# Criss-cross attention: the mixed tile laid out by channel block, row group, column and row, and a row mix on two 64-key tiles and then on four 32-key tiles

## The edit

`mixed` was channel, channel block, row, column; it becomes channel, channel block, row group, column, row in the group. Four rows of one column are then adjacent, and the input and the output of the second stage are handed over in the same order. The 96 keys of a row were cut in three parts of 32, each mixed by four matmuls on four tiles of 32 array rows, one for each row of x (48 float32 matmuls for a group). Now two parts of 64 keys are mixed for two rows at a time on two tiles of 64 array rows, first rows 0 and 1, then rows 2 and 3, and the last 32 keys of all four rows on four tiles of 32 (32 float32 matmuls for a group). GpSimd writes the scaled weights to a tile of their own, in two instructions. The rows of x arrive in two transfers each and not in one, the same bytes in all. The addition of a group is one instruction over four PSUM banks, with the row innermost, and no longer two over two banks each.

```diff
     free_at = kq_at + 4 * H * W
-    mixed = Place(nc, SBUF_BASE, kq_at).tensor("mixed", [P, KC, H, W])
+    mixed = Place(nc, SBUF_BASE, kq_at).tensor("mixed", [P, KC, GR, W, R])
     kq = Place(nc, kq_at, free_at).tensor("kq", [P, H * W])
...
     q_rows = [a.tensor(f"q_rows{i}", [P, TOK]) for i in range(QR)]
-    e_rows = [a.tensor(f"e_rows{i}", [W, PARTS, R, STRIP]) for i in range(GR)]
+    e_rows = [a.tensor(f"e_rows{i}", [W, R, L]) for i in range(GR)]
     idle = a.tensor("idle", [P, 512], BF16)
...
     xr = [c.tensor("xr0", [P, PARTS, C])]
-    e_in = [c.tensor(f"e_in{i}", [W, PARTS, R, STRIP]) for i in range(2)]
+    e_in = [c.tensor(f"e_in{i}", [W, R, L]) for i in range(2)]
+    p_rows = c.tensor("p_rows", [W, PARTS, P])
     pt_rows = c.tensor("pt_rows", [P, PARTS, W])
     xr.append(d.tensor("xr1", [P, PARTS, C]))
-    assert PARTS == S and PARTS * STRIP == W
+    assert PARTS == S and PARTS * STRIP == W and R == 4
+    UPPER, LOWER, REST = range(PARTS)
+    X_PART = {UPPER: 0, REST: 1, LOWER: 2}
     w_hi, w_lo, w_sum = [], [], []
...
     def mixed_col(i, s):
-        return mixed[:, :, :, i * S + s]
+        return mixed[:, :, :, i * S + s, :]
     def mixed_bank(s):
-        return bank[B_Z[s]][:, 0:KC * H].rearrange("c (k h) -> c k h", k=KC)
+        return bank[B_Z[s]][:, 0:KC * H].rearrange("c (k g r) -> c k g r", k=KC, r=R)
...
     def part(p, half, side):
-        rows = slice((2 * p + side) * R, (2 * p + side + 1) * R)
-        return mixed[:, half * KH:(half + 1) * KH, rows, :].rearrange("c k r w -> c k (r w)")
+        return mixed[:, half * KH:(half + 1) * KH, 2 * p + side, :, :].rearrange("c k w r -> c k (w r)")
     def part_lo(p, half, side):
-        rows = slice((2 * p + side) * R, (2 * p + side + 1) * R)
-        return mixed_lo[half][:, :, rows, :].rearrange("c k r w -> c k (r w)")
+        return mixed_lo[half][:, :, 2 * p + side, :, :].rearrange("c k w r -> c k (w r)")
     def operand(p, q):
...
         def keep_exps(g):
             sp.wait_ge(row_exps_made, g + 1)
-            sp.dma_start(e_scratch[g], e_rows[g][:, :, :, :].rearrange("w i r l -> w (i r l)")).then_inc(row_exps_kept, 16)
+            sp.dma_start(e_scratch[g], e_rows[g][:, :, :].rearrange("w r l -> w (r l)")).then_inc(row_exps_kept, 16)
         def load_w_v(k):
...
                     wait_col_mixed(W - XC + c)
-            sp.dma_start(xr[g % 2][r * STRIP:(r + 1) * STRIP, :, :], x[n].rearrange("(p i) c -> p i c", i=PARTS)).then_inc(
-                xr_loaded[g % 2], 16)
+            keys = x[n].rearrange("(j t) c -> j t c", t=PARTS)
+            even, odd = (slice((r % 2) * 2 * STRIP + at, (r % 2) * 2 * STRIP + at + STRIP) for at in (0, STRIP))
+            if r < 2:
+                sp.dma_start(xr[g % 2][even, 0:2, :], keys[:, 0:2, :]).then_inc(xr_loaded[g % 2], 16)
+                sp.dma_start(xr[g % 2][odd, 0, :], keys[:, 2, :]).then_inc(xr_loaded[g % 2], 16)
+            else:
+                sp.dma_start(xr[g % 2][even, 2, :], keys[:, 0, :]).then_inc(xr_loaded[g % 2], 16)
+                sp.dma_start(xr[g % 2][odd, 1:3, :], keys[:, 1:3, :]).then_inc(xr_loaded[g % 2], 16)
         def load_exps(g):
             if g >= 2:
-                sp.wait_ge(p_rows_turned, g - 1)
-            sp.dma_start(e_in[g % 2][:, :, :, :].rearrange("w i r l -> w (i r l)"), e_scratch[g]).then_inc(
+                sp.wait_ge(p_rows_made, 2 * (g - 1))
+            sp.dma_start(e_in[g % 2][:, :, :].rearrange("w r l -> w (r l)"), e_scratch[g]).then_inc(
                 e_in_loaded[g % 2], 16)
...
                 pool.wait_ge(factor_t_made, 1)
-            nc.gpsimd.tensor_tensor(e_in[g % 2][:, :, :, :], e_in[g % 2][:, :, :, :],
-                                    factor_t[:, g * R:(g + 1) * R].unsqueeze(1).unsqueeze(3).to_broadcast([W, PARTS, R, STRIP]),
+            else:
+                pool.wait_ge(p_rows_turned, g)
+            exps = e_in[g % 2][:, :, :].rearrange("w r (j t) -> w r t j", t=PARTS)
+            scale = factor_t[:, g * R:(g + 1) * R]
+            nc.gpsimd.tensor_tensor(p_rows[:, 0:2, :].rearrange("w p (r t j) -> w (p r) t j", r=2, t=2), exps[:, :, 0:PARTS:2, :],
+                                    scale.unsqueeze(2).unsqueeze(3).to_broadcast([W, R, 2, STRIP]), ALU.mult).then_inc(p_rows_made, 1)
+            nc.gpsimd.tensor_tensor(p_rows[:, 2, :].rearrange("w (b c j) -> w b c j", b=2, c=2),
+                                    exps[:, :, 1, :].rearrange("w (c b) j -> w b c j", b=2),
+                                    scale.rearrange("w (c b) -> w b c", b=2).unsqueeze(3).to_broadcast([W, 2, 2, STRIP]),
                                     ALU.mult).then_inc(p_rows_made, 1)
         def sum_operands(p):
...
                 normalise_rows(2 * p + 2)
+            sum_operands(p)
+            if p < PAIRS - 1:
                 normalise_rows(2 * p + 3)
-            sum_operands(p)
     def _(pe):
...
             else:
-                pe.wait_ge(row_added, 2 * g)
-            pe.wait_ge(xr_loaded[g % 2], (g // 2 + 1) * R * 16)
-            for i in range(PARTS):
+                pe.wait_ge(row_added, g)
+            pe.wait_ge(xr_loaded[g % 2], (g // 2 + 1) * R * 2 * 16)
+            for i, pair in ((UPPER, (0, 1)), (LOWER, (2, 3))):
                 for k in range(KC):
-                    for r in range(R):
-                        last = mix_part(g, r, i, k, slice(r * STRIP, (r + 1) * STRIP), i == PARTS - 1)
-                        if i == PARTS - 1 and k == KC - 1:
-                            last.then_inc(row_mixed[r], 1)
+                    for r in pair:
+                        mix_part(g, r, i, k, slice((r % 2) * 2 * STRIP, (r % 2 + 1) * 2 * STRIP), k == 0, False)
+            for k in range(KC):
+                for at, r in enumerate((0, 2, 1, 3)):
+                    last = mix_part(g, r, REST, k, slice(at * STRIP, (at + 1) * STRIP), False, True)
+                    if k == KC - 1:
+                        last.then_inc(row_mixed[r], 1)
         def turn_factor(i):
...
         def turn_p_rows(g):
-            pe.wait_ge(p_rows_made, g + 1)
+            pe.wait_ge(p_rows_made, 2 * (g + 1))
             if g == 0:
             else:
-                pe.wait_ge(row_added, 2 * (g - 1) + 1)
+                pe.wait_ge(row_added, g)
             for i in range(PARTS):
-                last = turn(bank[turned_bank(g)][:, i * W:(i + 1) * W], e_in[g % 2][:, i, :, :].rearrange("w r l -> w (r l)"), W)
+                last = turn(bank[turned_bank(g)][:, i * W:(i + 1) * W], p_rows[:, i, :], W)
             last.then_inc(p_rows_turned, 1)
         def turn_first_rows(i):
...
                 row = g * R + r
-                last = nc.scalar.activation(e_rows[g][:, :, r, :],
-                                            bank[A_S[g % len(A_S)]][0:W, r * L:(r + 1) * L].rearrange("w (l i) -> w i l", i=PARTS), ACT.Exp,
+                last = nc.scalar.activation(e_rows[g][:, r, :], bank[A_S[g % len(A_S)]][0:W, r * L:(r + 1) * L], ACT.Exp,
                                             bias=nmax_row[:, row:row + 1], accum_out=sum_row[:, row:row + 1])
...
             if q in (0, 1):
-                act.wait_ge(row_added, 4 * p + 2)
+                act.wait_ge(row_added, 2 * p + 1)
             elif q == 5:
-                act.wait_ge(row_added, 4 * p + 4)
+                act.wait_ge(row_added, 2 * p + 2)
             else:
...
-        def add_part(g, h, at):
-            for r in (2 * h, 2 * h + 1):
+        def add_part(g, at):
+            for r in range(R):
                 dve.wait_ge(row_mixed[r], g + 1)
-            rows = mixed[:, :, g * R + 2 * h:g * R + 2 * h + 2, at].rearrange("c k r w -> c r k w")
-            return nc.vector.tensor_tensor(rows, banks[2 + h][:, :, 0:KC * W].rearrange("c r (k w) -> c r k w", k=KC)[:, :, :, at],
-                                           rows, ALU.add)
+            sums = mixed[:, :, g, at, :]
+            return nc.vector.tensor_tensor(sums, row_banks[:, :, 0:KC * W].rearrange("c r (k w) -> c k w r", k=KC)[:, :, at, :], sums, ALU.add)
         def add_first_rows(i):
                     dve.wait_ge(col_kept[s], GC - 1)
-                for h in range(R // 2):
-                    add_part(0, h, slice(0, W - S))
+                add_part(0, slice(0, W - S))
...
                 dve.wait_ge(wv_lo_made, W_COUNT)
-            for h in range(R // 2):
-                add_part(g, h, slice(W - S if g == 0 else 0, W)).then_inc(row_added, 1)
+            add_part(g, slice(W - S if g == 0 else 0, W)).then_inc(row_added, 1)
         def split_low_half(p, i):
```

More of the change, by code:

```diff
@@ L57, in tensor, with criss_cross_attention @@
         return t
-def criss_cross_attention(nc, x, xt, w_kq_in, b_kq, w_v_in, b_v, gamma, out):
+def criss_cross_attention(nc, x, xt, xs, w_kq_in, b_kq, w_v_in, b_v, gamma, out):
     H, W, C = x.shape
@@ L155, in criss_cross_attention @@
     t1 = d.tensor("t1", [P, KH, TOK])
```

(28 more changed lines are left out.)

## What the kernel has to compute

```python
q, k, v = x @ Wq + bq, x @ Wk + bk, x @ Wv + bv          # 64, 64 and 512 channels
sv = einsum('bhwc,bgwc->bhwg', q, k) + NEG_INF on g == h   # column scores
sh = einsum('bhwc,bhuc->bhwu', q, k)                       # row scores
a = softmax(concatenate([sv, sh], -1))
y = einsum('bhwg,bgwc->bhwc', a[..., :96], v) + einsum('bhwu,bhuc->bhwc', a[..., 96:], v)
out = gamma * y + x
```

## Baseline

| | before |
|---|---|
| median of 3 runs | 468.64 us (468.25 to 470.75) |
| profiled execution | 472.18 us |
| its span, slowest core (core 2) | 470.4 us |
| spans of the 8 cores | 462.2 to 470.4 us |
| TensorE matmul busy | 449.7 us (96%) |
| VectorE busy | 371.4 us (79%) |
| ScalarE busy | 290.2 us (62%) |
| GpSimd busy | 153.4 us (33%) |
| DMA queue, share of 16 engines | 77.7% |
| chain of waits: TensorE / L737 / L724 | 90% / 15% / 15% |

### Profiler output for the unedited kernel

How to read it: one execution, slowest core, us unless ns; L and a number is a source line. 1 busy time by engine, 2 the same in 40 slices (tenths; PEclk the granted TensorE clock), 3 DMA queues, 4 the chain that set the end, 5 groups by cost and what they waited for, 6 DMA issues and landing times.

```text
span 470.4 us, 16598 instructions; the slowest of 8 cores (462.2 to 470.4 us)
## 1 busy us (share of the span) xinstructions
PE 449.7 (96%) x5762; PEld 412.6 (88%) x5762; DVE 371.4 (79%) x553; ACT 290.2 (62%) x764; POOL 153.4 (33%) x161
## 2 busy tenths in 40 slices
PE   8999999899989998899999999999999999899996
PEld 4799999578978886789999999999999999899985
DVE  3899999677858876569888878797878888768885
ACT  4589997879969998455535354436354363526361
POOL 6444443964425440214313131313223131313030
PEclk9999999999989998999999999999999999989999
DMA  7999996768856779776979887979888797858262
GB/s 206 313 310 328 303 282 224 159 160 200 211 151 195 220 198 233 187 232 180 261 191 282 167 299 171 294 177 281 196 254 237 220 261 192 261 128 275 62 227 102
DMA packets 40256, 103.84 MB, mean 221 GB/s; under 512 B 6384, under 2 KB 12272, under 8 KB 40176
## 3 DMA queue, kind: packets, MB, share of 16 engines
q1 hardware_dynamic: 40176, 102.79, 77.7%
HBM read 80.35 MB, written 22.41 MB: 218 GB/s over the span
## 4 chain that ended last, share of the span: by engine, by line
PE 90%; issue 4%; DVE 3%; POOL 2%; ACT 0%; DVEq 0%; ACTq 0%; POOLq 0%
PE banks L737 15%; PE banks L724 15%; PE banks L824 14%; PE banks L831 12%; PE banks L825 12%; PE banks L638 4%; PE banks L631 4%; PE banks L614 4%; PE banks L634 4%; PE banks L649 3%; PE banks L619 2%; PE banks L667 2%; POOL k_cols L566 1%; POOL q_cols L565 1%; DVE mixed L1201 1%
## 5 line engine op out<-in xcount | busy, mean ns | idle before, releaser
L824 PE MATMUL banks<-op_hi,w_hi 128*128 128x384 f32 x336 | 118.5, 353 | 2.4 <-DVE mixed L1201 1.5
L825 PE MATMUL banks<-op_hi,w_lo 128*128 128x384 f32 x336 | 114.1, 340 | 0.0
L962 ACT CAST op_hi<-mixed 128x768 fp32r<-128x768 f32 x72 | 60.1, 836 | 69.3 <-PE banks L831 65.6
L724 PE MATMUL banks<-pt_cols,xc 128*64 128x96 f32 x1536 | 76.6, 256 | 8.0 <-issue 6.3
L724 PEld LDWEIGHTS banks<-pt_cols,xc 128*64 128x64 f32 x1536 | 69.0, 143 | 14.1 <-issue 10.1
L737 PEld LDWEIGHTS banks<-pt_rows,xr 32*128 32x128 f32 x2304 | 66.8, 187 | 8.3 <-issue 8.3
L737 PE MATMUL banks<-pt_rows,xr 32*128 32x96 f32 x2304 | 70.8, 273 | 2.1 <-issue 1.6
L824 PEld LDWEIGHTS banks<-op_hi,w_hi 128*128 128x128 f32 x336 | 63.3, 188 | 6.7 <-issue 4.5
L1201 DVE TENSOR_TENSOR mixed<-banks,mixed 128x768 f32<-128x768 f32 x54 | 51.5, 954 | 17.5 <-PE banks L831 17.5
L825 PEld LDWEIGHTS banks<-op_hi,w_lo 128*128 128x128 f32 x336 | 63.6, 189 | 0.0
L590 POOL TENSOR_TENSOR e_in<-e_in,factor_t 96x384 f32<-96x384 f32 x24 | 22.0, 917 | 123.1 <-DMA e_in<-row_exps 110.7
(11 more groups left out here) (86 smaller groups left out, 818.7 us busy)
## 6 DMA issues: line engine op xcount, KB each, us to landing
xc<-x SPq DMA_DIRECT2D x96, 192.0 KB, 4.0
xr<-x SPq DMA_DIRECT2D x96, 192.0 KB, 4.1
xa<-xt SPq DMA_DIRECT2D x22, 768.0 KB, 10.8
mixed<-xt SPq DMA_DIRECT2D x33, 384.0 KB, 6.0
out<-mixed SPq DMA_DIRECT2D x32, 384.0 KB, 5.4
xo<-xt SPq DMA_DIRECT2D x15, 384.0 KB, 5.4
out<-xo SPq DMA_DIRECT2D x15, 384.0 KB, 3.9
row_exps<-e_rows SPq DMA_DIRECT2D x24, 144.0 KB, 4.2
```

The lines of the kernel that those rows point to most:

```text
L724: last = nc.tensor.matmul(bank[B_Z[s]][at:at + MIX_COLS, k * H:(k + 1) * H], xc[n % XC][:, k * P + at:k * P + at + MIX_COLS], pt_cols[i % ...
L824: nc.tensor.matmul(y, w_hi[weight][:, k, cols], hi[:, k, :], start=first and k == 0, stop=False, skip_group_check=True)
L825: nc.tensor.matmul(y, w_lo[weight][:, k, cols], hi[:, k, :], start=False, stop=False, skip_group_check=True)
L962: nc.scalar.copy(op_hi[n % HI][:, :, :], operand(p, q)).then_inc(op_hi_made, 1)
```

## Expected

TensorE, busy 24.92 of 25 us, was taken to bound the second stage. Rounds of two would save up to 8.8 us, likeliest 6 to 7, and faster copies perhaps 1 us: 462 us, range 457 to 469.

## On the chip

The kernel needs nearly the same time, 0.34% less.

The changed kernel takes 467.54 us (median of 14 runs) and the kernel before 468.85 us (median of 14 runs, on the same chips). The ratio is 0.9966, with a 95% interval of 0.9951 to 0.9981: 0.3% faster, 1.3 us at the medians. On the chip of the last two experiments cores 0 to 3 ran at a granted clock of 0.94, and so those two are compared through cores 4 to 7.

What follows compares the result with a forecast made beforehand.

Steps and rivals of the forecast that it cites:

- a cheaper row mix: Second stage, TensorE: 16 of 24 rounds a group become rounds of two; 8.8 us saved at most, 6 to 7 likeliest.
- the cost of handing out four instructions and not two: Row mix against column mix: 0.123 against 0.100 us a round; 0.023 us saved for each round of two.
- the weight columns as a doubt: Row mix: part of the 0.123 us a round may be loading 128 weight columns, not 64; then 6 to 7 us saved.
- TensorE holds it: Column stage: TensorE busy 92.46 of 100 us, so shorter copies of a column would give perhaps 1 us.
- 1 us might come of faster copies: Column stage: copies of 0.844 us for 384 elements write runs of four and may shorten, giving perhaps 1 us.
- my way to the other side: Second stage, VectorE: bank-stride addition doubling to 3.7 us a group would give about 475 us; chance of slower 0.17.
- The x rows of the row mix: Transfers twice as many and smaller, at a DMA share of 0.84: land in time, 1 us lost now and then.
- GpSimd's second instruction: Scaling of the weights on GpSimd: the extra instruction is hidden and costs no time.

Runs made afterwards that it cites:

- the last two experiments: Changed kernel loading half the row mix's weight columns after group 0: 462.69 us; changed kernel with 48-matmul mix put back and fewer x bytes from group 2: 480.75 us.

## Review

### Why the prediction was wrong

I forecast 462 us (457 to 469), a gain of some 6.6 us that was to come from a cheaper row mix. The kernel took 467.54 us, within the range, but the gain is 0.3%, a fifth of the forecast, and it came from elsewhere.

**The main cause of the measured outcome.** Two effects nearly cancel. The new row mix is not shorter but longer, by 0.17 us a group or 4.1 us over 24 groups, since a round of matmuls costs the same 111.6 ns with two in it as with four, and the change from tiles of 64 rows to tiles of 32 costs 0.17 us. Against it, TensorE has a third fewer instructions to fetch in the mixes, and so stands less often without instructions: its stops at the boundaries of 256 instructions came to 6.5 us a core before and 1.3 us after. The granted clock fell to half behind the longer stops, and over the whole span the clock cost 3.5 us a core before and 0.8 us after. By this estimate 5.2 and 2.7 us are won against 4.1 us lost, and 1 us more is lost to later data in the column stage. The sum is the 3 us by which the median core of the profiled executions became shorter. The profiled execution of before was a long one, and at the medians of the runs 1.3 us are left.

Runs show both sides. With the tile size changed seven times a group and not once, each mix took 1.065 us more and the kernel 490.88 us. With only the row mix put back to 48 matmuls it took 472.73 us, against 469.43 us of the kernel before on the same chip, although each mix was 0.17 us shorter again; its stops inside the mixes came to 2.9 us a core, where the changed kernel has none. With two thirds of the mix's input bytes left out of that kernel, and every instruction at its place, these stops fell from 3.2 to 0.5 us a core (four cores, one execution, another chip).

**The step that failed: "I read the difference as the cost of handing out four instructions and not two."** The rows had 0.123 us a round for the row mix and 0.100 for the column mix. The difference is real (111.6 and 82.6 ns from the start of one round to the next; busy time over rounds is blurred by the ends of the matmuls and by stops; a round is the two or four instructions that run side by side), but its cause is the number of weight columns, 128 against 64. The trace before could have told it: the column scores, two side by side with 96 weight columns, start every 85 ns. With only 64 of 128 weight columns in the row mix, and as many instructions, a round fell from 111.6 to 82.5 ns. So 16 rounds of two in the place of four saved nothing, where I had booked 8.8 us. I had named the weight columns as a doubt and taken off 2 us for them; they were the whole.

The Trainium skill says it in "TensorE: Matmul & The Clock Gate", section LDWEIGHTS: a load takes columns / 1.2 ns whatever the number of rows, which I estimate from it at 107 ns for 128 columns and 80 for 96. The steps in the trace agree to within 6%, with 111.6 and 85 ns a round, and with no difference between 32 and 64 rows; the loads' own records are longer, 187 ns at 128 columns, and overlap. At 64 columns something else sets the 82.6 ns; no run here varied the 96 moving columns.

**What the sum left out: the change of the tile size.** I took the two forms of the mix as if they could follow each other freely. They can't: 208 and 187 ns stand where 112 would, once a group. "TensorEngine Tiling (Array Packing)", section Tiling Modes (Key Properties), in the Trainium skill says that changing the tiling mode drains TensorE. The runs agree and give the price: 0.17 us with one change, and 1.065 us for six more.

**What it left out on the other side: instructions as a load on the transfers.** Of the column stage I said that TensorE holds it, and that 1 us might come of faster copies. With the old layout put back the stretch up to group 2's mix took 111.0 us, with the new one 109.8 and before 115.3. So the copies may have given the 1.2 us, as said, and some 4.3 us came without them. The part that is clear of the spread between the cores lies between group 0's mix and group 1's: 8.1 us before and 4.0 us after, as there is no stop behind group 0's mix any more. I had counted that mix at 0.37 us. The waits listed under "issue" (idle time for which the profile shows no releaser) were on the page before, 6.3 us at the column mix and 1.6 us in a row mix, and I used neither. "Runtime: NRT & Kernel Launch", section Instruction fetch mechanics, in the Trainium skill describes how an engine's instructions come in blocks of 16 KB, 256 instructions, through a DMA queue of its own, and calls the cost of a block mostly hidden. The trace shows those blocks (49 before, 43 after), but here the cost is not hidden: the stops at the boundaries are 0.7 to 3.1 us, and the measurement decides.

**What held.** The addition with a PSUM bank's stride innermost was my way to the other side, at 3.7 us a group; it takes 1.76 us in the second stage, no more than the two instructions of 0.95 us did. The x rows of the row mix, in twice as many transfers, landed in time: TensorE has no wait for them in the kernel after. GpSimd's second instruction is hidden. The x of the columns was a little later than before: the waits for it are 1.2 us a core in after and 0.4 in before.

**What stays open.** With the row mix put back and the new layout kept, the kernel is 3.3 us slower than the kernel before, although TensorE's instructions are the same and stand at the same places. Its stops inside the mixes are longer (2.9 us a core against 1.5), 2.4 us a core of its lower clock lie in stretches at 0.81 that follow no stop, and a pair of groups takes 0.07 us more; why, was not tried. It was also not tried why a given block comes late, beyond the DMA load, nor how much of the gain is the number of instructions and how much the places where the boundaries fall: with 64 instructions fewer in front, and the same mixes behind, the stops inside the mixes fell from 2.9 to 0.5 us a core. What speaks for the number is that in the changed kernel no mix has a stop at any place, the place of the old stops included. Each of these sums is from one profiled execution.

### What to carry to other kernels

Before matmuls are packed in fewer and larger instructions, find what sets the step from one start to the next: with float32 weights of 128 columns and 96 moving columns it was the number of weight columns, and rows of the array that are filled better gained nothing here. Keep one tile size through a stretch, or change it rarely. And read the idle time put down to "issue" on a busy engine: where an engine with many short instructions meets a DMA share of 0.8 and more, instructions saved can be worth more than the work they did, also through the clock that falls behind a stop. To tell such a stop from others, number the engine's instructions in the trace and see whether the gaps stand at one place of every 256.

### What the runs showed of the hardware

- A round of float32 matmuls on row tiles takes 111.6 ns at 128 weight columns and 96 moving columns, with two tiles of 64 rows as with four of 32; 82.5 ns at 64 weight columns.
- A change between tiles of 64 and of 32 rows takes 0.17 to 0.18 us.
- TensorE can run out of instructions for 0.7 to 3.1 us. 30 of 31 gaps of the kernel before stand at one place of every 256 instructions, and 28 of the 31 end 1.3 to 1.8 us after a 16 KB block of its instruction queue has landed. With a third fewer instructions in the mixes (43 blocks and not 49) these stops came to 1.3 us a core and not 6.5, and to none in the second stage; with a DMA share of 0.47 and not 0.71 those inside the mixes went from 3.2 to 0.5 us (four cores).
- Between 95 and 455 us the kernel before has 13 stretches at a granted clock of 0.50, all right behind a stop of 1.8 to 3.3 us. Stretches of 7 to 15 us at a granted clock of 0.81 came without a stop, on two neighbouring cores at once and in some executions only: 2.4 us a core lost with the mix put back, none in before and after.
- A copy of 384 elements from PSUM takes ScalarE 844 ns if it writes single elements 384 bytes apart, and 470 ns if it writes runs of four.
- VectorE reads PSUM with a step of a bank between neighbouring elements at no extra cost: 1.76 us for 1536 elements a partition, 0.95 us for 768 without it.
